# A two-layer graph network on one core: loops of three pairs, key and query rows on joined weight parts, new orders

### What does this kernel compute?

```
h = relu(layernorm(x))
x = x + adj @ (h @ weight) + bias
h = relu(layernorm(x))
feat_proj = (h @ fc_w + fc_b) as 8 heads of 256
q, k = feat_proj @ q_w + q_b, feat_proj @ k_w + k_b
logits = q + k^T, masked by adj: + (1 - adj) * -1e9
attn = softmax(leaky_relu(logits, 0.01))
out = (attn @ feat_proj, heads side by side) @ fp_w + fp_b + h
x = x + sigmoid(out)
```

### What was edited?

U goes from 4 to 3: the hardware loops hold three pairs, and nearly all buffers that were two and taken in turns are three, by pair mod 3 (res becomes one; x1 and feats go from four to three). To make room, the weights of the setup and the three key buffers share one tile, so that the first three loads of keys wait for the last use of fp_w in the setup. The semaphores of loads, stores and keys are no longer one for each parity.

The high and low parts of u lie side by side as one operand of 64 columns (high parts in rows 0 to 15 of the result, low parts in rows 32 to 47), and both graphs of a pair are one moving operand of 256 columns. So `queries_keys` is four matmuls instead of twelve; it now also contains low by low. ScalarE copies the rows of the low part out of PSUM, and a new function of VectorE adds them, the bias and the rows of the high part. The keys of both graphs are 32 rows apart, and 40 rows are stored rather than 16.

The orders of the steps of all engines are new, the lead of most works over the pair in hand is shorter, and RING, TRING and G_RANK go with them. The steps of ScalarE, GpSimd and the queue are as new as those shown, and are cut here, as are the buffers' declarations.

```diff
@@ -22,15 +22,16 @@
 GC = H * D // BANK
 CH = HC * P
 KEYS = J * H
-ROWS = 2 * KEYS
+ROWS = 2 * H
 KQ = 32
-U = 4
+HALF = 32
+U = 3
 RSIZE = 4
 
 
-RING = ((3, 0), (6, 0), (7, 0), (4, 0), (1, 1), (0, 1), (2, 1), (5, 1))
-TRING = ((0, 0), (1, 0), (2, 0), (3, 0))
-G_RANK = (1, 0, 0, 1, 1, 0, 0, 1)
+RING = ((7, -1), (1, 0), (2, 0), (3, 0), (0, 0), (4, 0), (6, 0), (5, 0))
+TRING = ((3, -1), (0, 0), (1, 0), (2, 0))
+G_RANK = (1, 0, 0, 1, 1, 0, 1, 0)
...
         m_hi, m_lo = sb("m_hi", [P, DT, H, D + 2], F32R), sb("m_lo", [P, DT, H, D + 2], F32R)
-        none = sb("none", [P, J, DT, ROWS])
-        u_hi, u_lo = sb("u_hi", [P, J, DT, ROWS], F32R), sb("u_lo", [P, J, DT, ROWS], F32R)
+
+        none = sb("none", [P, DT, 2 * HALF])
+        u = sb("u", [P, DT, 2 * HALF], F32R)
         qk = sb("qk", [P, DT, 2])
...
-        kq, kqT = bank1[0:ROWS, 0:P], bank1[:, P:2 * P]
+        kq, kqT = bank1[0:2 * HALF, 0:J * P], bank1[:, J * P:J * P + P]
...
             def keys_out(p, q):
-                sp.wait_ge(a_kq, p + 1)
-                sp.dma_start(key_rows[q], kq_sb[q][0:KEYS]).then_inc(s_rows[q], 16)
+                sp.wait_ge(v_kq, p + 1)
+                if has(p - 1):
+                    sp.wait_ge(s_rows, 16 * p)
+                sp.dma_start(key_rows[q][0:HALF + H], kq_sb[q][0:HALF + H]).then_inc(s_rows, 16)
 
             def keys_in(p, q):
 
+                sp.wait_ge(s_rows, 16 * (p + 1))
+                if has(p - 1):
+                    sp.wait_ge(s_keys, 16 * p)
                 sp.wait_ge(a_qs, p + 1)
-                sp.wait_ge(s_rows[q], 8 * (p - q % 2) + 16)
-                sp.dma_start(keys[q].rearrange("p j h n -> p (j h n)"),
-                             key_rows[q].rearrange("r n -> (r n)").partition_broadcast(P)).then_inc(s_keys[q], 16)
+                if not has(p - U):
+                    sp.wait_ge(v_cpart, H * DT)
+                sp.dma_start(keys[q].rearrange("p j h n -> p j (h n)"),
+                             key_rows[q].rearrange("(j r) n -> j (r n)", j=J)[:, 0:H * P].partition_broadcast(P))\
+                  .then_inc(s_keys, 16)
 
             def step(i, q):
-                if has(i):
-                    store(i, q)
-                if later(i + 6):
-                    load(i + 6, (q + 2) % U)
-                if has(i + 3):
-                    keys_in(i + 3, (q + 3) % U)
-                if has(i + 4):
-                    keys_out(i + 4, q)
+                if later(i):
+                    load(i, q)
+                if has(i - 4):
+                    keys_in(i - 4, (q + 2) % U)
+                if has(i - 6):
+                    store(i - 6)
+                if has(i - 3):
+                    keys_out(i - 3, q)
 
             setup()
-            pipeline(sp, step, 0, 6)
-            for q in range(2):
-                sp.wait_ge(s_stored[q], 16 * (NP // 2))
...
@@ -345,13 +361,15 @@
                 pe.wait_ge(v_hTlo, p + 1)
 
             def queries_keys(p, q):
-                mm = split(kq,
-                           [((u_hi[:, j, dt, :], u_lo[:, j, dt, :]), (hT_hi[q][:, j, dt, :], hT_lo[q][:, j, dt, :]))
-                            for j in range(J) for dt in range(DT)])
+
+                for dt in range(DT):
+                    for h in (hT_lo, hT_hi):
+                        mm = pe.matmul(kq.rearrange("r (j n) -> r j n", j=J), u[:, dt, :], h[q][:, :, dt, :],
+                                       start=dt == 0 and h is hT_lo, stop=dt == DT - 1 and h is hT_hi)
                 mm.then_inc(pe_kq, 1)
 
             def turn_queries(p, q):
-                pe.wait_ge(a_kq, p + 1)
+                pe.wait_ge(v_kq, p + 1)
                 pe.transpose(kqT, kq_sb[q][:], ident[:]).then_inc(pe_kqT, 1)
 
             def project(p, q, n):
...
@@ -385,42 +403,44 @@
                     mm.then_inc(pe_y, 1)
 
             def step(i, q):
+                if has(i - 1):
+                    project(i - 1, (q + 2) % U, 7)
+                    attend(i - 1, 0, 1)
+                if later(i + 1):
+                    transpose_h(i + 1, (q + 1) % U)
+                if has(i):
+                    project(i, q, 1)
+                if has(i - 1):
+                    transpose_p(i - 1, 1, 1)
+                if has(i):
+                    project(i, q, 2)
+                if later(i + 1):
+                    h_ready(i + 1)
+                    queries_keys(i + 1, (q + 1) % U)
+                if has(i):
+                    project(i, q, 3)
+                if has(i - 1):
+                    attend(i - 1, 1, 0)
+                if has(i):
+                    project(i, q, 0)
                 if has(i + 1):
                     turn_queries(i + 1, (q + 1) % U)
-                if has(i):
-                    project(i, q, 3)
                 if has(i - 1):
                     attend(i - 1, 1, 1)
                 if has(i):
                     transpose_p(i, 0, 0)
+                    project(i, q, 4)
                     project(i, q, 6)
-                    project(i, q, 7)
+                if later(i + 2):
+                    transform(i + 2, (q + 2) % U)
+                if has(i):
+                    transpose_p(i, 0, 1)
+                    project(i, q, 5)
+                    attend(i, 0, 0)
                 if later(i + 3):
-                    aggregate(i + 3, (q + 3) % U)
-                if has(i):
-                    transpose_p(i, 0, 1)
-                    project(i, q, 4)
-                    attend(i, 0, 0)
+                    aggregate(i + 3, q)
+                if has(i):
                     transpose_p(i, 1, 0)
-                if has(i + 1):
-                    project(i + 1, (q + 1) % U, 1)
-                if later(i + 2):
-                    transpose_h(i + 2, (q + 2) % U)
-                if has(i):
-                    attend(i, 0, 1)
-                if has(i + 1):
-                    project(i + 1, (q + 1) % U, 0)
-                if later(i + 2):
-                    h_ready(i + 2)
-                    queries_keys(i + 2, (q + 2) % U)
-                if has(i):
-                    transpose_p(i, 1, 1)
-                    attend(i, 1, 0)
-                if has(i + 1):
-                    project(i + 1, (q + 1) % U, 2)
-                    project(i + 1, (q + 1) % U, 5)
-                if later(i + 3):
-                    transform(i + 3, (q + 3) % U)
 
             setup()
             pipeline(pe, step, 1, 3)
...
+            def keys_queries(p, q):
+                dve.wait_ge(a_kq, p + 1)
+                if has(p - U):
+                    dve.wait_ge(pe_kqT, p - U + 1)
+                    dve.wait_ge(s_keys, 16 * (p - U + 1))
+                for j in range(J):
+                    s = slice(j * P, (j + 1) * P)
+                    r = dve.scalar_tensor_tensor(out=kq_sb[q][j * HALF:j * HALF + ROWS], in0=kq[0:ROWS, s],
+                                                 scalar=kq_bias[0:ROWS, 0:1], in1=kq_low[:, s], op0=ALU.add,
+                                                 op1=ALU.add)
+                r.then_inc(v_kq, 1)
...
             def step(i, q):
+                if later(i + 3):
+                    stats0(i + 3, q)
+                if has(i - 1):
+                    g_low(i - 1, 4)
+                if later(i + 3):
+                    mean0(i + 3, q)
+                if has(i - 1):
+                    inverse(i - 1, 1, 1)
+                    pT_low(i - 1, 1, 0)
+                if has(i):
+                    mask_min(i, q, 0, 0)
+                if has(i - 1):
+                    g_low(i - 1, 7)
+                    g_low(i - 1, 6)
+                if has(i):
+                    leaky(i, 0, 0)
                 if later(i + 1):
                     hT_low(i + 1, (q + 1) % U)
                 if has(i):
+                    mask_min(i, q, 0, 1)
+                    mask_min(i, q, 1, 1)
+                if later(i + 1):
+                    keys_queries(i + 1, (q + 1) % U)
+                if has(i):
+                    inverse(i, 0, 0)
+                    leaky(i, 0, 1)
+                if has(i - 1):
+                    pT_low(i - 1, 1, 1)
+                if has(i):
                     g_low(i, 1)
-                    mask_min(i, q, 0, 0)
-                    leaky(i, 0, 0)
-                    mask_min(i, q, 0, 1)
-                if has(i - 1):
-                    pT_low(i - 1, 1, 1)
-                if has(i):
                     mask_min(i, q, 1, 0)
-                    leaky(i, 0, 1)
-                    inverse(i, 0, 0)
+                    inverse(i, 0, 1)
+                    g_low(i, 2)
+                if later(i + 2):
+                    ah_rest(i + 2, (q + 2) % U)
+                if has(i - 1):
+                    add_feats(i - 1, (q + 2) % U)
+                if has(i):
                     leaky(i, 1, 0)
+                    leaky(i, 1, 1)
+                    pT_low(i, 0, 0)
+                    g_low(i, 3)
                     g_low(i, 0)
-                    mask_min(i, q, 1, 1)
```

(227 more changed lines are left out.)

46 lines of the change are left out of this document (21 added, 25 removed).

### Where does the old version spend its time?

One profiled execution on the slowest core, in us unless ns is written; L12 is line 12 of the kernel. 1 busy time (PEld: TensorE's weight loads), 2 busy tenths in 40 slices (PEclk: granted clock), 3 DMA queues, 4 the chain that ended last, 5 costly groups with the idle time before them and its releaser, 6 DMA issues.

```text
span 1507.0 us, 32030 instructions
## 1 busy us (share of the span) xinstructions
PE 1463.6 (97%) x9640; PEld 1309.5 (87%) x9640; DVE 1249.0 (83%) x4267; ACT 1078.9 (72%) x3480; POOL 1079.1 (72%) x1292
## 2 busy tenths in 40 slices
PE   7999999999999999999999999999999999999998
PEld 6888998988988888888888888888888888888887
DVE  5888887878878798787887888878887888888886
ACT  3677777777767677676776767767777777777776
POOL 2677776777767777776876767767777677777765
PEclk8899999999999999999999999999999999999999
DMA  4222122122121221221221212212212112122211
GB/s 170 86 92 99 59 92 99 54 94 85 63 98 61 87 98 58 90 98 50 98 98 50 98 57 91 98 57 91 84 72 91 73 74 99 66 81 98 84 49 44
DMA packets 33410, 123.70 MB, mean 82 GB/s; under 512 B 4640, under 2 KB 8096, under 8 KB 25120
## 3 DMA queue, kind: packets, MB, share of 16 engines
q1 hardware_dynamic: 33024, 122.77, 21.5%
q10 hardware_dynamic: 288, 0.01, 0.0%
HBM read 105.46 MB, written 17.30 MB: 81 GB/s over the span
## 4 chain that ended last, share of the span: by engine, by line
PE 88%; issue 5%; ACT 3%; DVE 2%; POOL 1%; DMA 0%; DVEq 0%; POOLq 0%; SPq 0%; ACTq 0%
PE gbank L256 43%; PE ybank L256 22%; PE bank L256 9%; PE tbank L370 7%; PE bank L323 4%; PE bank L341 1%; ACT g_hi L707 1%; PE gbank L276 1%; ACT pT_hi L721 1%; ACT h L683 1%; DVE ah_lo L517 1%; DVE hT_lo L539 1%; PE bank L355 0%; DMA fp_sb<-fp_w_dram 0%; ACT ah_hi L678 0%
## 5 line engine op out<-in xcount | busy, mean ns | idle before, releaser
L856 POOL TENSOR_TENSOR att<-keys,t_pos 128x512 f32<-128x512 f32 x256 | 328.6, 1294 | 150.4 <-PE tbank L370 149.7
L256 PE MATMUL gbank<-m_hi,hT_lo 128*128 128x512 f32 x1024 | 427.9, 418 | 0.0
L256 PE MATMUL gbank<-m_lo,hT_hi 128*128 128x512 f32 x1024 | 405.5, 396 | 0.0
L256 PE MATMUL gbank<-m_hi,hT_hi 128*128 128x512 f32 x1024 | 404.6, 395 | 0.0
L714 ACT ACTIVATE att<-att 128x128 f32<-128x128 f32 x1024 | 396.5, 395 | 2.0 <-DVE att L570 2.0
L863 POOL TENSOR_TENSOR att<-att,rinv 128x512 f32<-128x512 f32 x256 | 289.5, 1131 | 143.9 <-DVE rinv L575 142.1
L721 ACT ACTIVATE pT_hi<-tbank 128x512 fp32r<-128x512 f32 x256 | 153.4, 599 | 285.5 <-PE tbank L370 285.5
L546 DVE TENSOR_TENSOR g_lo<-gbank,g_hi 128x512 fp32r<-128x512 f32 x512 | 336.6, 678 | 24.6 <-ACT g_hi L707 22.2
L707 ACT ACTIVATE g_hi<-gbank 128x512 fp32r<-128x512 f32 x512 | 289.7, 595 | 43.9 <-PE gbank L256 43.9
L256 PE MATMUL ybank<-g_hi,pT_lo 128*128 128x256 f32 x1024 | 301.2, 294 | 0.0
L563 DVE TENSOR_SCALAR_CACHE_REDUCE att<-att,qs 128x128 f32<-128x128 f32 x1024 | 291.1, 340 | 0.0
(11 more groups left out here) (89 smaller groups left out, 2433.2 us busy)
## 6 DMA issues: line engine op xcount, KB each, us to landing
keys<-key_rows SPq DMA_DIRECT2D x64, 1024.0 KB, 5.3
g_in<-graph_dram SPq DMA_DIRECT2D x64, 512.0 KB, 3.3
out_dram<-res SPq DMA_DIRECT2D x64, 256.0 KB, 2.0
fp_sb<-fp_w_dram SPq DMA_DIRECT2D x4, 512.0 KB, 9.2
att<-fc_wT_dram SPq DMA_DIRECT2D x2, 512.0 KB, 6.5
feats<-fc_wT_dram SPq DMA_DIRECT2D x2, 512.0 KB, 9.9
key_rows<-kq_sb SPq DMA_DIRECT2D x64, 8.0 KB, 1.3
w_f<-w_dram SPq DMA_DIRECT2D x1, 256.0 KB, 8.3
```

Source lines behind the costliest of these rows:

```text
L256: mm = pe.matmul(out_ap, w, m, start=first and n == 0, stop=last and n == len(terms) - 1)
L856: gp.tensor_tensor(a, keys[q][:, j, c * HC:(c + 1) * HC, :], t_pos[q][:, j, :].unsqueeze(1).broadcast_to([P, HC, P]), ALU.add)\
```

### What were the times without the change?

| | value |
|---|---|
| median time | 1509.34 us |
| the profiled execution, its own time | 1508.82 us |
| span of that execution | 1507.0 us |
| PE busy | 1463.6 us (97%) |
| DVE busy | 1249.0 us (83%) |
| ACT busy | 1078.9 us (72%) |
| POOL busy | 1079.1 us (72%) |
| granted TensorE clock, mean | 0.987 |
| PE groups of `attend` one pair apart inside a loop, in the chain of waits | 733.28, 755.52 and 777.76 us |
| DVE add and minimum, 128x128, mean of one | 340 ns |
| DVE low part of a bank (g_lo), 128x512, mean of one | 678 ns |
| DVE pT_lo waiting for ACT pT_hi | 85.0 us in all, 122 times |

### What did the forecast say?

The prediction took TensorE to bound the kernel and summed 1509 - 18 (rows) - 3 (jumps) + 1 (fuller VectorE, later first key load) = 1489, or about 1490 us, 8 in 10 between 1463 and 1520.

### Faster or slower?

The edit saved 3.4% of the run time.

The changed kernel takes 1457.54 us (median of four runs, 1457.19 to 1458.05) beside 1508.87 us for the kernel before in the same comparison: a ratio of 0.966, 95% interval 0.9645 to 0.9678.

A forecast was written before the change was run, and what follows sets the result against it.

The forecast's parts named there:

- What bounds the kernel: Whole kernel: TensorE bounds it, busy 1463.6 of 1507.0 us, idle in the loop almost only at the jumps back.
- First term: Key and query rows on TensorE: four matmuls for twelve save 0.28 us a pair, 64 times, 18 us.
- Second term: VectorE's jumps back: 18 instead of 12, each stalling TensorE about 1.3 us; 23 us against 26.6 before, 3 us less.
- The price of the old stalls: TensorE at VectorE's old jumps: twelve stalls of 2.33 us while it needs hT_lo, 26.6 us in all.
- Third term: VectorE's two new additions a pair: 19.3 us of work becomes 19.8; 1 us allowed, with the later first key load.

### Why was the prediction wrong?

**Main cause.** With VectorE's steps written out in the kernel before, so that it never jumps back, and nothing else changed, the kernel took 1470.28 us instead of 1508.86: the old jump cost 38.6 us, three quarters of the 51.3 us gained. In a loop of four pairs VectorE's body was 240 instructions long as built, and at each of 12 jumps VectorE stood for some 4.1 us (48.6 in all) for its own instructions. In a loop of three it has 192, and VectorE never stands. That the length of the body does it was shown in two ways. With VectorE's loop alone made six pairs long in the changed kernel, and the code ahead of it the same, the gap was back at each of 8 jumps and the kernel took 1471.96 us instead of 1457.54. And the changed kernel with its 18 jumps was kept and only waits that are already met were put into the body: with 228 instructions as built it took 1458.57 us, with 264 it was 1491.84 us, with a gap of 2.4 us at each jump and 74 packets of instructions loaded in 1000 us where the changed kernel loads none. The Trainium skill, Runtime: NRT & Kernel Launch, section Instruction fetch mechanics, says that a taken branch whose target is not in the part of the code that is held forces a fetch before execution can go on. The traces agree: from VectorE's branch back to the instruction behind it 2.8 us pass in the kernel before and 0.3 in the changed one. The sizes do not agree: that section of the Trainium skill gives blocks of 16 KiB, or 256 instructions, two of them held, while here the packets of VectorE's instruction queue are 8 KB (0.45 MB in 55) and come one at a time, and a round of 304 instructions, counted in the trace, is already loaded anew. The measurement stands.

**What bounds the kernel: right.** TensorE set the pace, and after the change it is busy in all of the 1340 us between 60 and 1400.

**First term, the key and query rows, 18 us: right.** The changed kernel with the old twelve matmuls took 1476.27 us, 18.7 more than with four. The size was partly luck: the forecast took its 0.28 us a pair from a row right behind a stall; in the steady part four matmuls save 0.25, and 0.04 to 0.06 come from a cheaper matmul behind them.

**Second term, the jumps, 3 us: this step failed.** It said that each jump of a loop of three keeps the gap of 4.2 us, that there are 18 of them instead of 12, and that each stalls TensorE for 1.3 us, 23 us in all. The gap was treated as the price of a jump. The profile before did not say that: ScalarE, GpSimd and TensorE jump too, and none had idle time named "issue" in the loop. In place of 23 us the stalls are nil. The stall itself was estimated from the wrong chain, the bank for projection 1, which in the changed kernel is free 2.6 us ahead of its use. What comes first behind a late VectorE is the bank for projection 2, 1.1 us ahead, and then hT_lo, 1.4 us ahead; a gap of 4.2 us would have cost about 3 us a jump (an estimate from these). That the forecast's 1.3 us is also what was measured with the loop of six pairs is chance: there the gap was 2.4 us.

**The price of the old stalls was also too low.** The forecast counted the 26.6 us in which TensorE is shown idle. Behind six of the twelve stalls, every second one, TensorE ran 3.4 us at half clock, another 10 us. Together that is 36.8 of the 38.6 us. The half clock could have been read from the trace of the kernel before: the twelve small matmuls behind the stall that ended at 801.17 us stood 0.107 us apart, those behind the stall that ended at 709.70 only 0.06. The last 2 us are in the stalls as well: from the last matmul's start to the next one's it is 2.73 us at 801.17 (from 798.44), of which 2.33 are shown as idle and 0.23 are usual, so 0.17 a stall go unseen.

**Third term, VectorE too full, 1 us: no cost.** The forecast gave VectorE 19.8 us of work a pair, and it has that: 1203.7 of 1340 us busy, with 22.01 us a pair. It waits longer for others in some places (46.8 us for TensorE in front of x) and less in others (2.6 us for pT_hi, 85.0 before), and never holds TensorE up. Without a gap at the jump there are 2 us to spare in each pair.

**The sum.** 38.6 for the jumps and 18.7 for the rows are 57.3 us; 6.0 us are given back, which the changed kernel with the old rows shows against the kernel before without jumps (1476.27 and 1470.28 us): 4 us of them are a dearer matmul behind the twelve in the new order. That leaves the 51.3 us measured. The forecast had 18 and 3 us of gain and 1 us of loss: the second term is 35.6 us short, and 5 us go the other way.

### What carries over to other kernels?

Where an engine shows idle time named "issue" in front of the first instruction behind a loop's jump, look at the instruction queue in the steady part: here packets came there in every round just where the body was too long for VectorE, and a shorter body, or straight code, took the gap away and not only its effect. Count a loop's length for each engine before adding work or waits to it, since here 36 more instructions cost 1 us and 36 more again 33 us. And price a stall of TensorE with the matmuls behind it, not only with its own length.

### What was not expected of the hardware?

- Counted from branch to branch in the traces, a round of VectorE's loop is 240 instructions in the changed kernel and 276 with 11 waits in each of two places of a step: no gap. It is 304 in the kernel before, 312 with 24 waits in each place and 473 in the loop of six pairs: a gap at each jump. So in these kernels the edge lies between 276 and 304. Whether it also shifts with the place of the loop in the code was not tried. TensorE's loop of 639 instructions as built in the kernel before has no gap, so the edge is not the same for all engines.
- The gap differs: 4.2 us in the loop of four pairs of the kernel before, 2.4 us in the changed kernel with a loop of six pairs and with 24 waits. In the kernel before two packets belong to one gap, one after the other: the first at 704.60 us, a register instruction at 706.39, the next packet at 707.01, and hT_lo at 708.96. In the loop of six one packet, at 663.51 us, is followed by the instructions at 665.30 and 665.40, and the next packet, at 665.91, holds nothing up. Why the second one is waited for in one kernel and not in the other was not tried.
- Of stalls of nearly equal length (2.08 to 2.40 us) only every second was followed by half clock, and none of the stalls of up to 1.0 us in the changed kernel with a loop of six pairs or with 24 waits were.
- Straight code of VectorE over the whole run, with 26 packets of instructions loaded in 1000 us, cost nothing that the trace shows.
